# Sorting 200,000 edges: the first stage behind each turn reads its lower halves from PSUM, and the codes are made from the exponent field

## The edit

There are three parts. **First**, loads and codes. Both queues now load halves of the destinations first (64 partitions each) and then halves of the sources, and there are two semaphores, `dst_in` and `src_in`. DVE starts with `high_i` and the codes of the destinations, then makes the keys, then the codes of the sources. A code pass shifts bits into the exponent field of a float and makes both words by adding and subtracting: five instructions with one source tensor each instead of six, of which three had two source tensors. This changes which row of the histogram stands for which node, so `glue_matrices` has to build its matrices with a permutation. ACT makes `high4` ahead of its work on W1, where it came behind it.

**Second**, the turns. ACT copies upper halves alone, and the first stage behind the turn takes the lower halves from PSUM (`columns`, `direct`). At levels 8 to 13, J to T, ACT applies the sign to the upper halves, and DVE to the lower ones by a per-partition scalar. At level 12 the last 128 columns have no sign, so the second part of that stage is split in two. The J to T turns of levels 14 and 15 stay as they were.

**Third**, `glue_matrices` has nine instructions more.

```diff
+        halves_of = lambda level, left: left == "T" or level == LEVELS or 1 << level - PLO < P
...
-sp.dma_start(dst_i[:, 0:MAIN], edge_index[1, 0:MAIN * P].rearrange("(p t) -> p t", p=P)).then_inc(edges_in, 16)
-sp.wait_ge(edges_set, 1)
-for row, tile in ((1, dst_i), (0, src_i)):
-    sp.dma_start(tile[0:SIDE, USED:WIDE], edge_index[row, MAIN * P:EC * P].rearrange("(p t) -> p t", t=P)).then_inc(edges_in, 16)
...
+for row, tile, landed in ((1, dst_i, dst_in), (0, src_i, src_in)):
+    sp.dma_start(tile[0:P // 2, 0:MAIN], edge_index[row, 0:MAIN * P // 2].rearrange("(p t) -> p t", t=MAIN)).then_inc(landed, 16)
+    if row:
+        sp.wait_ge(edges_set, 1)
+    sp.dma_start(tile[0:SIDE, USED:WIDE], edge_index[row, MAIN * P:EC * P].rearrange("(p t) -> p t", t=P)).then_inc(landed, 16)
...
-act.dma_start(src_i[:, 0:MAIN], edge_index[0, 0:MAIN * P].rearrange("(p t) -> p t", p=P)).then_inc(edges_in, 16)
-for row, tile in ((1, dst_i), (0, src_i)):
-    act.dma_start(tile[:, MAIN:EC], edge_index[row, MAIN * P:EC * P].rearrange("(p t) -> p t", p=P)).then_inc(edges_in, 16)
+for row, tile, landed in ((1, dst_i, dst_in), (0, src_i, src_in)):
+    act.dma_start(tile[P // 2:P, 0:MAIN], edge_index[row, MAIN * P // 2:MAIN * P].rearrange("(p t) -> p t", t=MAIN)).then_inc(landed, 16)
+    act.dma_start(tile[:, MAIN:EC], edge_index[row, MAIN * P:EC * P].rearrange("(p t) -> p t", p=P)).then_inc(landed, 16)
+act.wait_ge(codes_set, 1)
+for j in range(4):
+    ins = nc.scalar.activation(high4[:, j, :], high_i[:, 0:USED], ACT.Identity, bias=neg_place[:, j:j + 1])
+ins.then_inc(places_set, 1)
...
+    h = 1 << (level - 1 - PLO if left == "T" else PLO - 1)
     for q, c, w in pieces_of(level):
         act.wait_ge(turned, PIECES[turns] + q + 1)
+        upper = lambda tile: tile.rearrange("p (q two h) -> p q two h", two=2, h=h)[:, :, 1, :]
         if left == "T" or level == LEVELS or level == SHORT and c == MAIN:
-            ins = nc.scalar.copy(dst[:, c:c + w], ps[q][:, 0:w])
+            ins = nc.scalar.copy(upper(dst[:, c:c + w]), upper(ps[q][:, 0:w]))
         elif half < P:
-            ins = nc.scalar.activation(dst[:, c:c + w], ps[q][:, 0:w], ACT.Copy,
+            ins = nc.scalar.activation(upper(dst[:, c:c + w]), upper(ps[q][:, 0:w]), ACT.Copy,
                                        scale=sign[:, level - PLO:level - PLO + 1])
...
-dve.wait_ge(edges_in, 160)
...
+def codes(side, node, up):
...
+    link(V.tensor_scalar(step, node[:, 0:USED], up, 63 << 23, ALU.logical_shift_left, ALU.bitwise_and))
+    V.tensor_scalar(way_up, step, float(127 - 32 << 23), None, ALU.add)
+    link(V.tensor_scalar(step, step, -1.0, float(127 + 31 << 23), ALU.mult, ALU.add))
+    for half, word in enumerate((step, way_up)):
+        ins = V.tensor_scalar(bit4[:, 2 * side + half, 0:USED], word.bitcast(F32), 0.25, None, ALU.subtract)
+    link(ins)
+dve.wait_ge(dst_in, 96)
+V.tensor_scalar(high_i[:, 0:USED], dst_i[:, 0:USED], 6, None, ALU.arith_shift_right).then_inc(codes_set, 1)
+codes(0, dst_i, 23)
 V.tensor_scalar(mid_c, dst_i, P - 1, K_DST, ALU.bitwise_and, ALU.logical_shift_left)
 V.tensor_scalar(place_c, dst_i, K_DCH - 7, 63 << K_DCH, ALU.logical_shift_left, ALU.bitwise_and)
+dve.wait_ge(src_in, 96)
 link(V.tensor_scalar(one_s, src_i, K_BLK - 7, 63 << K_BLK, ALU.logical_shift_left, ALU.bitwise_and))
 V.scalar_tensor_tensor(out=mid_c, in0=src_i, scalar=P - 1, in1=mid_c, op0=ALU.bitwise_and, op1=ALU.bitwise_or)
 link(V.tensor_tensor(place_c, place_c, one_s, ALU.bitwise_or))
...
                                  op0=ALU.bitwise_xor, op1=ALU.bitwise_or)
 ins.then_inc(sorted_to, 1)
 dve.wait_ge(sorted_to, 1)
-V.tensor_scalar(high_i[:, 0:USED], dst_i[:, 0:USED], 6, None, ALU.arith_shift_right).then_inc(codes_set, 1)
-place, mid, in_half = place_c[:, 0:USED], mid_c[:, 0:USED], half_c[:, 0:USED]
-for side, (node, at_bit) in enumerate(((dst_i[:, 0:USED], 0), (src_i[:, 0:USED], PLO))):
-    V.tensor_scalar(place, node, 26 - at_bit, 3 << 26, ALU.logical_shift_left, ALU.bitwise_and)
-    V.tensor_scalar(mid, node, 21 - at_bit, 7 << 23, ALU.logical_shift_left, ALU.bitwise_and)
-    link(V.tensor_scalar(in_half, node, 5 + at_bit, 1, ALU.arith_shift_right, ALU.bitwise_and))
-    link(V.scalar_tensor_tensor(out=place, in0=place, scalar=float(ONE_BITS), in1=mid, op0=ALU.add, op1=ALU.add))
-    for half in range(2):
-        ins = V.scalar_tensor_tensor(out=bit4[:, 2 * side + half, 0:USED], in0=in_half, scalar=float(half), in1=place.bitcast(F32),
-                                     op0=ALU.is_equal, op1=ALU.mult)
-    link(ins)
+codes(1, src_i, 23 - PLO)
...
-def exchange(o_low, o_high, low, high, turned_sign):
+def exchange(o_low, o_high, low, high, turned_sign, low_sign=None):
+    if low_sign is not None:
+        V.scalar_tensor_tensor(out=o_low, in0=low, scalar=low_sign, in1=high, op0=ALU.mult, op1=ALU.min)
+        return V.scalar_tensor_tensor(out=o_high, in0=low, scalar=low_sign, in1=high, op0=ALU.mult, op1=ALU.max)
...
-    V.tensor_scalar(to_low[:, 0, :], ident[:], half2[:, 0:1], 0.25, ALU.mult, ALU.mult)
-    V.tensor_scalar(to_low[:, 1, :], diff[:], 64.0, 0.25, ALU.is_equal, ALU.mult)
-    V.tensor_scalar(to_block[:, 0, :], diff[:], -64.0, 0.25, ALU.is_equal, ALU.mult)
-    link(V.tensor_scalar(to_block[:, 1, :], ident[:], half2[:, 1:2], 0.25, ALU.mult, ALU.mult))
+    V.tensor_scalar(row_i[:, 0:1], chan_i[:, 0:1], 3, 3, ALU.bitwise_and, ALU.logical_shift_left)
+    V.tensor_scalar(row_i[:, 1:2], chan_i[:, 0:1], 2, 7, ALU.arith_shift_right, ALU.bitwise_and)
+    link(V.tensor_scalar(row_i[:, 2:3], chan_i[:, 0:1], 96, None, ALU.bitwise_and))
+    link(V.tensor_tensor(row_f[:, 0:1], row_i[:, 0:1], row_i[:, 1:2], ALU.add))
+    link(V.tensor_scalar(row_f[:, 0:1], row_f[:, 0:1], -1.0, 15.5, ALU.mult, ALU.add))
+    link(V.tensor_scalar(row_f[:, 0:1], row_f[:, 0:1], sign[:, 5:6], 15.5, ALU.mult, ALU.add))
+    link(V.tensor_tensor(row_f[:, 1:2], row_f[:, 0:1], row_i[:, 2:3], ALU.add))
+    link(V.tensor_scalar(of_row[:], iota_lo[:], row_f[:, 1:2], None, ALU.subtract))
+    V.tensor_scalar(to_low[:, 1, :], of_row[:], 64.0, 0.25, ALU.is_equal, ALU.mult)
+    V.tensor_scalar(to_block[:, 0, :], of_row[:], -64.0, 0.25, ALU.is_equal, ALU.mult)
+    link(V.tensor_scalar(of_row[:], of_row[:], 0.0, 0.25, ALU.is_equal, ALU.mult))
+    V.tensor_scalar(to_low[:, 0, :], of_row[:], half2[:, 0:1], None, ALU.mult)
+    link(V.tensor_scalar(to_block[:, 1, :], of_row[:], half2[:, 1:2], None, ALU.mult))
...
-    def columns(c0, c1):
+    def columns(c0, c1, direct=False, low_sign=None):
         sv = s[:, c0:c1].rearrange("p (q two h) -> p q two h", two=2, h=h)
         tv = t[:, c0:c1].rearrange("p (q two h) -> p q two h", two=2, h=h)
-        return exchange(tv[:, :, 0, :], tv[:, :, 1, way], sv[:, :, 0, :], sv[:, :, 1, way], neg)
+        lv = pp[c0 // FRONT][:, c0 % FRONT:c0 % FRONT + c1 - c0].rearrange("p (q two h) -> p q two h", two=2, h=h) if direct else sv
+        return exchange(tv[:, :, 0, :], tv[:, :, 1, way], lv[:, :, 0, :], sv[:, :, 1, way], neg, low_sign)
...
-        ins = columns(0, FRONT)
+        direct = from_turn and halves_of(level, "J" if domain == "T" else "T")
+        signed = direct and domain == "T" and level < LEVELS
+        low_sign = sign[:, level - PLO:level - PLO + 1] if signed else None
+        ins = columns(0, FRONT, direct, low_sign)
         if to_turn:
             ins.then_inc(front_sorted, 1)
         if from_turn:
             dve.wait_ge(moved, PIECES[turns])
-        ins = columns(FRONT, end)
+        if signed and level == SHORT:
+            columns(FRONT, MAIN, direct, low_sign)
+            ins = columns(MAIN, T, direct)
+        else:
+            ins = columns(FRONT, end, direct, low_sign)```

DVE's queue around the codes (`arena` holds all large buffers). Before, from the last steps of the keys on:

```order
L771 TENSOR_TENSOR arena<-arena 128x1691
L773 SCALAR_TENSOR_TENSOR arena<-arena,guard_i 128x1536
L773 SCALAR_TENSOR_TENSOR arena<-arena,guard_i 128x128
L779 TENSOR_SCALAR arena<-arena 128x1563
L782 TENSOR_SCALAR arena<-arena 128x1563
L783 TENSOR_SCALAR arena<-arena 128x1563
L784 TENSOR_SCALAR arena<-arena 128x1563
L785 SCALAR_TENSOR_TENSOR arena<-arena 128x1563
L787 SCALAR_TENSOR_TENSOR arena<-arena 128x1563 x2
```

More of the change, by code:

```diff
@@ L215, in gcn_kernel @@
         dch_i = sb("dch_i", [P, NH], I32)
-        row_i = sb("row_i", [P, 1], I32)
+        row_i = sb("row_i", [P, 3], I32)
+        row_f = sb("row_f", [P, 2], F32)
+        of_row = sb("of_row", [P, P], F32)
         low_key = sb("low_key", [P, NH], F32)
@@ L461, in _ @@
         def _(sp):
-            sp.dma_start(dst_i[:, 0:MAIN], edge_index[1, 0:MAIN * P].rearrange("(p t) -> p t", p=P)).then_inc(edges_in, 16)
-            sp.wait_ge(edges_set, 1)
-            for row, tile in ((1, dst_i), (0, src_i)):
-                sp.dma_start(tile[0:SIDE, USED:WIDE], edge_index[row, MAIN * P:EC * P].rearrange("(p t) -> p t", t=P)).then_inc(edges_in, 16)
```

(22 more changed lines are left out.)

2 lines of the change are left out of this document (1 added, 1 removed).

## The computation

```
h = x @ W
deg = segment_sum(ones, d); dis = rsqrt(deg)
out = segment_sum(h[s] * (dis[s] * dis[d])[:, None], d) + b
g = relu(gcn_conv(service_emb, W1, b1)); g = gcn_conv(g, W2, b2)
y = concat(user_emb[user], g[context]) @ fc_W + fc_b
```

## Where the time went without the edit

| | us |
|---|---|
| median of 3 runs | 830.97 |
| lowest and highest run | 829.26, 835.11 |
| the profiled execution, its own time | 830.44 |
| its span in the trace | 828.5 |
| DVE, PE, ACT busy in the span | 644.0, 591.6, 438.1 |

### Its profile

One profiled execution on the slowest core, in us unless ns is written; L12 is line 12 of the kernel. 1 busy time (PEld: TensorE's weight loads), 2 busy tenths in 40 slices (PEclk: granted clock), 3 DMA queues, 4 the chain that ended last, 5 costly groups with the idle time before them and its releaser, 6 DMA issues.

```text
span 828.5 us, 21545 instructions
## 1 busy us (share of the span) xinstructions
PE 591.6 (71%) x9437; PEld 555.5 (67%) x9437; DVE 644.0 (78%) x1309; ACT 438.1 (53%) x800; POOL 158.6 (19%) x128
## 2 busy tenths in 40 slices
PE   0412455666566672604879999999999999998598
PEld 0312455666566562504869999999999989998343
DVE  6999898989999998897899999999999111111286
ACT  0697388988899811123647777777777400000000
POOL 0200000000000002018726555565500000000500
PEclk9997677968869775556979999999999999999799
DMA  5000000000000000012524544444400499948277
...
DMA packets 28898, 90.95 MB, mean 110 GB/s; under 512 B 18859, under 2 KB 20832, under 8 KB 25984
## 3 DMA queue, kind: packets, MB, share of 16 engines
...
## 4 chain that ended last, share of the span: by engine, by line
DVE 54%; PE 33%; issue 6%; ACT 5%; DMA 1%; SPq 0%; POOL 0%; DVEq 0%; POOLq 0%
DVE arena L812 13%; DVE arena L813 13%; PE pp L1278 12%; PE pp L1261 6%; PE pp L1393 5%; DVE arena L987 5%; PE psY L1278 4%; DVE arena L983 4%; PE pp L1204 3%; ACT arena L607 3%; DVE arena L802 2%; DVE arena L970 1%; DVE arena L972 1%; DVE arena L967 1%; ACT arena L623 1%
## 5 line engine op out<-in xcount | busy, mean ns | idle before, releaser
L683 ACT CAST arena<-pp 128x512 uint16<-128x512 f32 x308 | 175.5, 573 | 76.9 <-PE pp L1261 70.5
L1261 PE MATMUL pp<-arena 128*128 128x128 fp8e4 x2401 | 191.7, 223 | 14.3 <-DVE arena L987 13.5
L607 ACT ACTIVATE arena<-arena,neg_word 128x520 fp8e4<-128x520 bf16 (+1 forms) x300 | 187.9, 727 | 0.0
L559 POOL DMA_INDIRECT arena<-ordered_keys,window x98 | 135.8, 1386 | 146.3 <-PE pp L1261 74.1
L1261 PEld LDWEIGHTS pp<-arena 128*128 128x128 fp8e4 x2401 | 151.9, 99 | 15.4 <-issue 15.0
L1278 PE MATMUL psY<-arena 128*128 128x96 bf16 x2401 | 151.2, 207 | 0.0
L812 DVE TENSOR_TENSOR arena<-arena 128x832 f32<-128x832 f32 (+4 forms) x153 | 130.2, 851 | 13.6 <-ACT arena L623 10.1
L1204 PE MATMUL pp<-ident,arena 128*128 128x128 f32 x226 | 47.3, 391 | 118.4 <-DVE arena L813 118.4
L813 DVE TENSOR_TENSOR arena<-arena 128x832 f32<-128x832 f32 (+4 forms) x153 | 129.8, 848 | 0.0
L1185 PE MATMUL psY<-arena 128*128 128x128 fp8e4 x1563 | 109.5, 237 | 28.3 <-DVE arena L802 28.3
L1185 PEld LDWEIGHTS psY<-arena 128*128 128x128 fp8e4 x1563 | 109.3, 143 | 29.0 <-issue 28.4
...
## 6 DMA issues: line engine op xcount, KB each, us to landing
...
arena<-adjacency_spill SPq DMA_DIRECT2D x8, 3136.0 KB, 11.5
...
```

Source lines behind the costliest of these rows:

```text
L559: nc.gpsimd.indirect_dma_start(gath[:, k, q, :], None, ordered, bass.IndirectOffsetOnAxis(ap=window[:, q, d:d + 1], axis=0)).then_inc(gat[ ...
L607: ins = nc.scalar.activation(cols8[n % BUFS][:, 4 * u:4 * u + 4, 0:c1 - c0], high4[:, :, c0:c1], ACT.Sign, bias=neg_word[:, u:u + 1], satu ...
L683: nc.scalar.copy(adj16[g % SLOTS][:, m0 * P:m1 * P], bank(gp)[:, 0:(m1 - m0) * P]).then_inc(evicted, 1)
L1261: ins = MM(bank(gp)[:, (n - n0) // 2 * P:((n - n0) // 2 + 1) * P], src8[h][:, n - a, :], dst8[h][:, :, n - a, :], start=n % 2 == 0, stop=n ...
```

## On the chip

The kernel now needs 1.0% less time.

| | before | changed |
|---|---|---|
| median of the runs, us | 830.25 (829.26 to 835.11, 4 runs) | **821.46** (820.41 to 823.72, 4 runs) |
| profiled execution, span | 828.5 | 819.7 |
| DVE's first long instruction | 9.25 | 9.27 |
| first stage of the sort | 35.24 | 28.61 |
| first stage to the end of the sort | 328.76 | 328.15 |

The ratio is 0.9896 (0.9867 to 0.9925); the forecast was 820.5. The last three lines add up to each span: of the 8.8 us between them, 6.63 lie ahead of the sort, 0.61 in it, 1.6 behind it, where the change has no part. ("End of the sort" is the first instruction that computes features from the sorted keys: 364.0 us before, 356.76 now.)

The account below looks back on a forecast made before the run. DVE was taken to bound the kernel (54% of the chain), with everything behind the sort starting from its keys. 2.35 + 6.73 + 4.18 - 1.44 - 0.12 - 1.77 = 9.93 us gained, giving 820.5; range 817.5 to 825.5.

Parts of the forecast that it names:

- Loads: Edge loads: with destinations first, DVE starts at 6.9 us instead of 9.25, gaining 2.35 us.
- Rival 1: Edge loads: small loads or receipts set the time, so no early start; 822.9 us, chance 0.14.
- Codes: Encode phase: two code passes of 4.75 us each replace 16.23 us, gaining 6.73.
- rival 2: Code passes: integer arithmetic runs at the slow rate; 823.7 us, or 827.0 with the subtractions too; chance 0.09.
- Copies and their price: Sort turns: shorter ACT copies gain 4.18 us, less 1.44 for the sign and 0.12 for the split.
- 0.68, less the sign and 0.12 of split: Level 12: both turns gain 0.68 us, less DVE's sign and split costs; forecast 0.32 for the level.
- PSUM as a source: First stages behind turns: DVE reading PSUM instead of SBUF costs nothing, 692 ns against 0.69 us for 512 columns.
- rival 3: DVE's PSUM reads: instruction heads no longer overlap, costing 5.9 us; 826.4 us, chance 0.10.
- rival 4: First J stages: PSUM streams more slowly in blocks or with a step, costing 27.7 us; 848.2 us, chance 0.04.
- rival 5: Turns: ACT's upper halves cost what whole copies did, so no 4.18 gain; 824.7 us, chance 0.04.
- The estimate of 0.065 us an instruction: 66 DVE instructions reading PSUM: 62 more fixed cycles each, 4.3 us in all, giving 824.8 for 820.5.
- Constants: `glue_matrices`: fifteen instructions take 2.96 us where six took 1.19, an exposed cost of 1.77.

Follow-up runs that it names:

- experiment 1: Changed kernel with both main loads whole (128 partitions each) on SP's queue, destinations first; 822.16 us in one run (before 829.22).
- experiment 2: Changed kernel with main loads halved by columns (128 partitions, 768 columns each) instead of by partitions; 819.89 us, ratio 0.9884.
- experiment 3: Changed kernel with partition halves, source loads held back until all destination loads have landed; 821.16 us in one run.
- experiment 11: Changed kernel plus column-halved loads, idle transposes, moved clamping and row numbers, but whole ACT copies and no PSUM reads; 814.0 us, ratio 0.9813.
- experiment 5: Kernel of experiment 2 plus 16 idle PE transposes ahead of level 12's J to T turn alone; 822.17 us in one run, sort 327.78.
- experiment 6: Kernel of experiment 2 with the row numbers' eight instructions and the index clamping moved off level 15's turns; 817.76 us, ratio 0.9841.
- The second series: The changed kernel once more, unaltered, with more runs; 822.01 us (6 runs) against 828.95 before (11 runs), ratio 0.9909.
- experiment 7: Kernel of experiment 2 plus idle PE transposes ahead of 14 of the 18 turns; 811.79 us, ratio 0.9785.
- experiment 10: Kernel before the change with nothing but the idle transposes ahead of the turns; 820.89 us, ratio 0.989.

## Afterwards

### Why the prediction held, point by point

The time is within 1 us of the forecast, though two of its steps failed and a third came out larger than forecast.

- **Loads, the step that failed (2.35, measured -0.02).** Rival 1 came true, but not for its reason: with the same small loads DVE starts at 7.25 and 7.19 in experiments 1 and 2. I took the rate of whole loads, 171 and 234 GB/s on average, for halves of 64 partitions as well, and took for granted that the queues drain in the order of issue. Experiments 1 to 3 put it right: at 128 partitions the step gives 2.02 or 2.08, 0.3 less than forecast, at 64 partitions nothing.
- **Codes (6.73, measured 6.65).** Two passes of 4.79 for 4.75. Integer arithmetic in TENSOR_SCALAR takes 0.97 to 0.98 for 1,563 columns, like the shifts: rival 2 is out.
- **Copies and their price (net 2.62, measured 2.35 in the table, 3.41 at equal clock in experiment 11).** The lengths came out as forecast (ACT's halves 377 ns, with sign 471; DVE's 512 columns 751 with sign for 687 without), and so did the levels that PE's clock left alone. At level 12 the step "0.68, less the sign and 0.12 of split" failed: it gave -0.13 for 0.32. PE's transposes came at the lower clock in place of the higher one, which the forecast didn't reckon with. Experiment 5 shows that cause by taking it away, and gets 0.35 of the 0.45 back; why the clock was low stays open. At equal clock the term was too small by 0.8: 0.50 of it is at level 13, where DVE starts late with whole copies for a reason that stays open, and 0.10 at each of levels 8 to 10.
- **PSUM as a source (0, measured 0).** 687 ns at a distance of 0.61, so rivals 3 and 4 are out, and ACT's halves cost 377 for 586, so rival 5 is out. The estimate of 0.065 us an instruction, 4.3 in all, which the prediction works out from the Trainium skill, page VectorE: DVE Perf Modes, isn't seen: neither the length nor the distance of starts grew.
- **Constants (1.77, measured 1.73).** Timeline of DVE, answering to the earlier trace rows:

```profile
298.45 0.21 DVE L842 TENSOR_SCALAR next_less<-diff 128x98 f32<-128x98 f32 x1
...
301.37 0.17 DVE L833 CAST idx_f<-uidx 128x4 f32<-128x4 int32 x1
...
303.60 0.69 DVE L826 TENSOR_TENSOR arena<-arena 128x512 f32<-128x512 f32 x1 [0.21 <-DVE ccl L837]
```

  The fifteen take 2.92 for 2.96, and nothing hides them, as forecast; experiment 6 moves eight of them and the clamping and gets 2.32 back.
- **The sum.** My terms made 9.93, the trace up to the sort's end has 7.24. The missing 2.7 (2.37 of the loads, 0.24 of the sort, 0.08 of the codes) were partly made good by 1.6 in the stretch behind the sort. That part is scatter: it lies inside the 462.3 to 466.2 that this stretch shows in all the profiles. With each step as it was measured the forecast would have been about 823; that the median came out nearer to 820.5 is partly luck. The second series has 822.01.
- **What I overlooked.** I read DVE's waits behind turns as waits for ACT and priced ACT's copies. I saw that PE paces the pieces at the T to J turns, from ACT's idle times between them, and took that pace as given. It was PE at the lower clock: 3.04 us for thirteen transposes that take 1.64 at the higher one (experiments 7 and 10).
